# Two transformer layers on eight cores: the diagonal pair of key tiles goes first in each unit of layer 1

## The edit

In layer 1 the key tiles of each unit are taken in the order 2c, 2c + 1, 0, 1, ..., 2c - 1 instead of 0, 1, ..., 2c + 1. The conditions that open an accumulation, close it, or wait for the maxima are moved to the tiles that are now first and last. Slot 0 has two tiles, so its order is as before. The tables of costs and bonuses are not changed.

```diff
         if l == 0:
             out += [(G, jp, i) for i in range(2 * c + 1) for jp in range(2)] + [(G, None, 2 * c + 1)]
         else:
-            out += [(G, u, i) for u in range(UNITS1) for i in range(2 * c + 2)]
+            tiles = list(range(2 * c + 2))
+            out += [(G, u, i) for u in range(UNITS1) for i in tiles[-2:] + tiles[:-2]]
...
-                        if i == 0:
+                        if i == 2 * c:
                             pe.wait_ge(s_free, NM)
...
-                                         start=((u == 0 or apart) and i == 0), stop=(i == 2 * c + 1), skip_group_check=True, tile_position=(0, BLOCK * j))
+                                         start=((u == 0 or apart) and i == 2 * c), stop=(i == (2 * c - 1 if c else 1)), skip_group_check=True, tile_position=(0, BLOCK * j))
...
-                    if e == FIRST_E[G] or (l == 1 and i == 0):
+                    if e == FIRST_E[G] or (l == 1 and i == 2 * c):
                         pe.wait_ge(max_in[batch_of(G, u if l else 0)], 16 * PIECES if l else 32)
```

## What the kernel has to compute

```python
x = _layernorm(x + _L0_attn_ref(x, ...))
x = _layernorm(x + _L0_ffn_ref(x, L0_ffn_rhs))
# layer 1 attention: H = 16, d = 8
KQV = einsum('bsd,ed->bse', x, W_KQV); K, Q, V = split(KQV); Q = _rope(Q); K = _rope(K)
scores = einsum('bhqd,bhkd->bhqk', Q, K) / sqrt(d)
scores = where(causal, -inf, scores)
heads = einsum('bhqk,bhkd->bhqd', softmax(scores), V)
x = _layernorm(x + heads_merged @ W_O.T)
x = _layernorm(x + _L1_ffn_ref(x, W1, b1, W2, b2))
```

## Where the time went without the edit

| what | value |
|---|---|
| time, median of 3 runs | 218.94 us (217.32 to 219.88) |
| the profiled execution's own time | 217.77 us |
| its span on the slowest core | 215.9 us |
| TensorE (PE) busy | 195.9 us, 91% |
| VectorE (DVE) busy | 169.1 us, 78% |
| ScalarE (ACT) busy | 127.5 us, 59% |
| GpSimd (POOL) busy | 81.9 us, 38% |
| the chain that ended last, share by engine | PE 55%, DVE 18%, issue 10%, ACT 7% |

### One profiled run, no edit

One profiled execution on the slowest core, in us unless ns is written; L12 is line 12 of the kernel. 1 busy time (PEld: TensorE's weight loads), 2 busy tenths in 40 slices (PEclk: granted clock), 3 DMA queues, 4 the chain that ended last, 5 costly groups with the idle time before them and its releaser, 6 DMA issues.

```text
span 215.9 us, 6765 instructions; the slowest of 8 cores (213.8 to 215.9 us)
## 1 busy us (share of the span) xinstructions
PE 195.9 (91%) x2525; PEld 122.4 (57%) x2525; DVE 169.1 (78%) x574; ACT 127.5 (59%) x262; POOL 81.9 (38%) x136
## 2 busy tenths in 40 slices
PE   7987999999999997999998999989876999999782
PEld 2564557665655764676574446556544656766371
DVE  0489998999979999988977899999730999941572
ACT  2233374647673576557466468565577668799720
POOL 8810031532798945534643044314331110022061
PEclk9999999999999999999999999999999999999998
DMA  5980003334910000241251330000044000000001
GB/s 147 256 122 12 6 17 95 86 77 132 197 11 2 0 5 2 58 118 28 77 123 49 92 77 5 1 5 3 2 112 93 6 1 5 7 1 3 3 12 36
DMA packets 17519, 11.24 MB, mean 52 GB/s; under 512 B 7109, under 2 KB 16069, under 8 KB 17477
## 3 DMA queue, kind: packets, MB, share of 16 engines
q1 hardware_dynamic: 17424, 10.64, 20.6%
q0 software_dynamic: 64, 0.18, 0.6%
HBM read 6.90 MB, written 2.23 MB: 42 GB/s over the span
## 4 chain that ended last, share of the span: by engine, by line
PE 55%; DVE 18%; issue 10%; ACT 7%; SPq 5%; DMA 3%; POOL 0%; DVEq 0%; POOLq 0%; ACTq 0%
PE ps_acc L1037 11%; PE ps_s L1045 8%; PE ps_st L1122 5%; DVE scratch L1598 5%; PE ps_acc L1030 5%; ACT probs L1161 4%; PE ps_st L1048 4%; PE ps_s L1048 3%; PE ps_st L1054 2%; SPq L853 2%; DMA QZ<-mrow_b 2%; PE ps_st L1045 2%; DVE mx L1601 1%; PE ps_s L1080 1%; PE ps_pt L913 1%
## 5 line engine op out<-in xcount | busy, mean ns | idle before, releaser
L1161 ACT ACTIVATE probs<-ps_st 128x512 f32<-128x512 f32 x152 | 84.7, 595 | 35.1 <-PE ps_st L1122 19.1
L1598 DVE CUSTOM_DVE_ANT_0 scratch<-ps_s,causal 128x256 bf16<-128x256 f32 (+3 forms) x128 | 63.3, 516 | 6.5 <-PE ps_s L1045 4.6
L1305 POOL TENSOR_SCALAR_AFFINE_SELECT probs<-probs 128x512 f32<-128x512 f32 (+1 forms) x40 | 21.7, 548 | 74.1 <-ACT probs L1161 73.7
L1601 DVE TENSOR_REDUCE mx<-ps_s 128x1 f32<-128x512 f32 x64 | 43.7, 682 | 7.3 <-PE ps_s L1048 7.2
L1045 PE MATMUL ps_s<-KT,queries 96*128 96x512 f32 (+2 forms) x96 | 32.9, 406 | 1.5 <-DVE mx L1601 1.1
L1122 PE MATMUL ps_st<-queries,KT 98*128 98x512 f32 x72 | 27.6, 435 | 0.0
L1030 PE MATMUL ps_acc<-probs,V 128*9 128x128 f32 x576 | 22.2, 273 | 2.5 <-ACT probs L1161 2.3
L1045 PEld LDWEIGHTS ps_s<-KT,queries 96*128 96x128 f32 x96 | 16.7, 189 | 10.5 <-DVE mx L1598 3.9
L1037 PE MATMUL ps_acc<-probs,V 128*32 128x256 f32 (+1 forms) x320 | 22.1, 366 | 0.2 <-issue 0.2
L1048 PE MATMUL ps_st<-QZ,KF 103*32 103x256 bf16 x448 | 20.5, 273 | 1.3 <-ACT probs L1161 0.5
L1037 PE MATMUL ps_acc<-probs,ones 128*32 128x256 f32 (+1 forms) x320 | 21.4, 358 | 0.0
(11 more groups left out here) (168 smaller groups left out, 301.6 us busy)
## 6 DMA issues: line engine op xcount, KB each, us to landing
queries<-QHL SPq DMA_DIRECT2D x24, 64.0 KB, 2.1
rope<-rope_in SPq DMA_DIRECT2D x4, 256.0 KB, 6.6
keys<-kq SPq DMA_DIRECT2D x8, 128.0 KB, 2.0
KF<-keys SPq DMA_DIRECT2D x4, 256.0 KB
packB<-packB_in SPq DMA_DIRECT2D x1, 963.0 KB, 7.7
xT<-xT_in SPq DMA_DIRECT2D x2, 256.0 KB, 5.4
xr<-xr_in SPq DMA_DIRECT2D x1, 512.0 KB, 13.8
packB<-packB_in SPq DMA_DIRECT2D x2, 256.0 KB, 3.1
```

Of the source, the lines that this page charges most:

```text
L1161: act.activation(probs[:, e % PROBS_RING, :], ps_st[e % ST_RING][:, :], ACT.Exp, scale=SCALE[GROUPS[E_STEPS[e][0]][0]]).then_inc(st_free, 1)
L1305: return pool.affine_select(out=view, in_=view, compare_op=ALU.is_ge, fill=0.0, base=0, pattern=[[0, heads], [1, P]], channel_multiplier=-1)
L1598: dve.tensor_tensor_reduce(out=scratch[:, m % 2, 0:w], in0=src, in1=(causal0, causal1)[l][:, 512 - w:512], scale=1.0, scalar=LOWEST, op0=A ...
L1601: dve.reduce_max(dst, src, axis=AX.X).then_inc(s_free, 1)
```

## Forecast, written ahead of the run

TensorE was taken to bound the stretch from 120 to 200 us where the change acts. 218.9 us, less 0.2 for the mask wait, plus 0.8 for poorer interleaving, gave about 219.5 us, range 216.6 to 223.0.

## On the chip

Slower: a run takes 1.1% more time than it did.

| | before | after |
|---|---|---|
| time, median of 12 runs each | 217.78 us (217.09 to 219.88) | 220.24 us (219.12 to 221.53) |
| ratio, 95% interval | | 1.0108 (1.0077 to 1.0138) |
| cores of the profiled execution | 213.8 to 215.9 us | 215.5 to 218.8 us |
| median span of the cores at full clock | 214.9 us | 216.4 us |
| median of the slowest core | 216.0 us | 218.35 us |

What follows compares the result with a forecast made beforehand.

Steps and rivals of the forecast that it cites:

- the likeliest class (within 1%): Whole kernel: time after the change within 1% of before, chance 0.58; faster by over 1% had 0.12.
- maxima, values and tail rounds will be interleaved otherwise: TensorE's stretches with 2.95 and 3.00 us idle: list scheduling reorders steps, poorer interleaving adds 0.5 to 1.5 us.
- that wait is small: TensorE's wait for GpSimd's masks: one wait of 0.6 us in all, though each mask takes about 0.63 us.
- The delay of the first pair of a unit: Start of each unit: first pair ready about 0.2 us later, mattering only where TensorE has just waited for the maxima.
- the end: End of the last unit: without the mask the last product starts at about 200.1 instead of 200.31, gaining 0.2 us.

Runs made afterwards that it cites:

- the first experiments: Early follow-up experiments, not listed singly; 13 runs of the unchanged kernel before were made beside them, with 0 of 104 cores below a mean granted clock of 0.9935.

## Review

### Why the forecast fell in its range and its reason did not hold

- **The forecast against the measurement.** A loss of 0.6 us, from 218.9 to 219.5 us, was forecast, with a chance of 0.30 for slower by over 1%. The kernel took 220.24 us against 217.78 us, 1.0108 times before (1.0077 to 1.0138). The direction was right, the loss was four times as large, and the likeliest class (within 1%) was missed by a little. That 219.5 us lies within 0.8 us of the measured time is partly luck: the forecast started from a median of three runs that was 1.2 us above the median of twelve, and this made up for part of the loss that it did not see.
- **The main cause of the outcome: masks on GpSimd that run beside VectorE's work on SBUF.** The moved masks are no longer and no more than before, but four of them (the collisions) fall on moments at which VectorE reads both operands, or its only one, from SBUF (the residual sum, the normalisation, and two splits of the row maxima). Those pieces took 1.05, 0.98, 0.52 and 0.62 us instead of 0.62, 0.59, 0.17 and 0.15 us, and TensorE waited for them. The last of the four follows from the third, which puts VectorE back by 0.35 us: with the new order in the last slot alone the third is not there, and the mask of the fourth, whole and moved, stretched nothing on any of 8 cores. With only these four masks cut to 4 of 128 columns, the cores that keep their clock ("full clock" below) went from 216.4 to 214.7 us and the kernel from 1.0108 to 1.0025 times before. The Trainium skill, page "SBUF — State Buffer", section "Who interferes with whom", says that a VectorE instruction with two SBUF inputs, or one in a 2-port mode, shares a port pair with GpSimd, that the one which comes second fully blocks until the first is done, and that a reduction never does. By that rule, the trace agrees for the splits and the residual sum, which have two SBUF inputs and are stretched by up to 0.47 us, and for the reductions, which take 0.66 to 0.69 us beside a mask and away from one. The normalisation has one SBUF input and was stretched by 0.39 us; the trace does not show which mode it runs in.
- **The second cause: TensorE's clock.** On 30 of 96 cores the mean granted clock was below 0.9935, which in the profiled executions tells of a fall before the last matmuls, and on the profiled core it was 0.50 from 160 to 164 us; before, 6 of 368 cores were below, and none of 104 in the runs beside the first experiments. Before the fall TensorE had been busy for 2.81 of 4 us on that core, with waits of 0.68, 0.38, 0.58 and 0.17 us since 153 us. With five idle matmuls put inside the first three of those waits no core of 40 fell, the slowest core went from 218.35 to 217.2 us, and the kernel from 220.24 to 219.04 us. What sets the fall off stays open. It is not the four collisions, as 23 of 80 cores fell without them. With all masks of layer 1 cut to 4 columns 3 of 72 fell, hardly more than in the kernel before beside it (6 of 200), so the masks bear on it in some other way. It is not the wait at the start of slot 2 alone, as the clock of the profiled core fell at 159.75 us, ahead of the product that waits there. Nor is it the busy share of that stretch alone: core 0 of the same execution was busy for 2.58 of the 4 us and kept its clock. The Trainium skill, page "TensorE: Matmul & The Clock Gate", section "A second HAM failure mode: psum-queue depth-cycling", tells of short idles between groups of matmuls that make the clock swing between its two levels. The fall here agrees in that only short waits stand before it; it is one low stretch and not a swing.
- **The step that failed: "maxima, values and tail rounds will be interleaved otherwise", for 0.5 to 1.5 us.** The forecast loss was to come from a poorer order of steps on TensorE. The scheduler, whose bonuses are keyed by step number, still gave nearly the same order: VectorE's and the DMA queue's did not change, and TensorE's has one transpose and one pair of products one place earlier. With the last slot alone reordered, that difference is there whole and the kernel took 1.0002 times before. The loss came from the same order at other moments, and not from another order.
- **The step that was mis-sized: "that wait is small".** The cost of a mask was read from TensorE's waits for GpSimd alone (0.6 us, once). That price was right, and it is not the only one: a mask is also paid by VectorE, which waits for nothing and merely shows longer instructions. No view of waits shows that stretch; only what TensorE then waits for VectorE appears. The delay of the first pair of a unit was seen and called harmless except behind a wait for the maxima; at the start of slot 2 it cost 0.26 us (2.58 to 2.84 us).
- **The step that held: the end.** A gain of 0.2 us was expected from the last product, which no longer waits for a mask. From the last exponential to the end it takes 16.20 instead of 16.51 us, a gain of 0.3 us.
- **The sum.** On the full-clock cores +1.7 us for the collisions, +0.3 us for the start of slot 2, -0.3 us for the end, and -0.3 us in slot 2 (between the 108th and the 114th of ScalarE's 152 exponentials), where TensorE's wait of up to about 1 us on some cores is gone without a cause that these runs show: +1.4 us, against +1.5 us measured (214.9 to 216.4). The slowest core stands 1.95 us above them instead of 1.1 us, which is the clock: +0.9 us. Together 2.3 us of the 2.5 us measured.

### What to carry to other kernels

When work of GpSimd on SBUF is moved in time, look in the timeline at what VectorE does at the new moment, and take the price from instructions of the same form that last longer, not from waits. A stretch of 0.35 us can also push later work under the next mask, so look for the second collision behind the first. If cores of one execution differ by 2 us, set their granted clocks beside their spans before anything else: here the fallen cores were 1.6 us longer than the others (218.0 against 216.4 us), and the slowest one is the time. Idle matmuls that are to hold the clock must go inside the wait, ahead of what TensorE waits for; put behind it they cost the full-clock cores 0.6 us.

### What was not expected of the hardware

- A GpSimd select over 128x512 elements of 0.64 us stretched a VectorE subtraction of four columns from 0.15 to 0.62 us, so the price is the rest of the mask (the subtraction ended at 178.63 us, the mask at 178.60) and not set by the size of the VectorE work.
- TensorE's clock fell to 1.2 GHz in the middle of a stream of matmuls, on the profiled core without a wait over 0.7 us, and 30 of 96 cores running the same program had a mean clock that tells of such a fall. It held on all of 40 when five idle matmuls, about 1.1 us by an estimate of 0.22 us each from their starts, were put into the waits between 153 and 158 us.
- Reordering two of the slots cost no less (1.015 times before, 1.0115 to 1.0185) than reordering all three (1.0108, 1.0077 to 1.0138): the full-clock cores were 0.3 us faster (216.1 against 216.4 us), but 16 of 32 cores had lost their clock instead of 30 of 96.
